# Mask products of 450 columns for 512, with whole-chunk factors built from two half-chunk factors

## The chip, the cores and the metric

The kernel runs on one core of one Trainium2 chip. The metric is the device time of one execution in microseconds (us), lower is better. Where several runs were made, the median is given. The trace is that of one profiled execution.

## The reference, cut to what matters

`x` is (2, 1024, 256). A routed mixture of 8 experts feeds a linear-attention layer of the RWKV-6 kind; its output is added to `x`; the sum goes through a second mixture (16 experts, two chosen for each token) and is added again. What the change touches is the recurrence in the middle:

```python
def step(S, inputs):
    rt, kt, vt, wt = inputs
    kv = kt[..., :, None] * vt[..., None, :]
    y = jnp.einsum('bhi,bhij->bhj', rt, S + u[None, :, :, None] * kv)
    S = wt[..., :, None] * S + kv
    return (S, y)
...
w = jnp.exp(-jnp.exp(ww)).reshape(b, t, H, HEAD)
y = _wkv6(r, k, v, w, time_faaaa)
```

A later token sees an earlier one's key and value through the product of all decays `w` between them. The product is an exponential of a sum of rates, `exp(-sum(rate))`, one for each of the 256 channels.

## The kernel before, in words

Each sequence of 1024 tokens is cut into 8 chunks of `CH = 128`. Within a chunk, pairs of tokens are taken level by level (`LEVELS = 7`): at level l a block of 2^l keys meets the block of 2^l rows behind it, so that each decay product splits into a factor for the key (from the key to the border between the blocks) and one for the row. Level 0 needs no factor; each of the six others has 64 keys and 64 rows. Between chunks a state is carried, which needs two more sets of factors: for each key the decay from it to the chunk's end, for each row that from the chunk's beginning to it, and the decay over the whole chunk.

All sums of rates come from TensorE. `masks(n, part)` (line 1157) multiplies a 128x128 tile of rates by a constant matrix of zeros and ones, `span[:, side, :]`, where side 0 is for keys (`left`) and side 1 for rows (`right`). Before the change `span` has 4 x 128 = 512 columns for a side: 6 x 64 for the levels, and from `FULL = 384` on 128 for the whole chunk. `q` numbers four tiles of a chunk (two halves of the channels, two sequences), so there are 8 chunks x 2 sides x 4 = 64 mask products. One fp32 product is two matmul records in the trace. The products alternate between two PSUM tiles `pm`, and a product waits until ScalarE has taken what was in its tile two products ago.

`factors(n, part)` on ScalarE (line 1359) turns each product into `exp(-sum)` in the tiles `wkv_left` or `wkv_right`. On VectorE `left_keys(c)` multiplies the keys of chunk c by them: `decay` (L1530), the whole-chunk keys `kfull` (L1531, L1532), and the six levels `kq` (L1536); it then signals `kq_ready`. `right_rows(c)` does the rows: `rfull` (L1548) and the six levels `rd` (L1550); it then signals `right_ready`. ScalarE's `put_apart(c, part)` spreads `rd` into `wkv_rp` (L1372, L1377), in two parts, each of which signals `spread_ready`; without these, TensorE's `weigh` can't begin the chunk.

The work is a loop of passes written out by hand, the same `for n in range(FIRST, NT)` on each engine, n from -5 to 15, one pass for one tile of 128 tokens of one of the two sequences:

- TensorE: `weigh(n+1, 0)` and `weigh(n+1, 1)` (L1179, 16 records), `masks(n, 0)` (4 records), `turn_yn(n-2)` (L1188), `weigh(n+1, 2)` and `weigh(n+1, 3)` (12 records), `project(n-2)` (L1194), `turn_x(n-3)` (L1204), `masks(n, 1)` (4 records), `turn_keys(n)` (L1226), `router` and `hidden` (L1211, L1216), `outputs(n)` (L1235 to L1247).
- ScalarE: every odd pass from 1 on `put_apart((n+1)//2, 1)`; then `normed` (L1415), `factors(n, 0)`, `columns` (L1397), `x_columns` (L1406), `choose_wide(n+1)` (L1389), `factors(n, 1)`, `keys(n)` (L1435), and in every even pass from 0 on `put_apart(n//2+1, 0)`.
- VectorE: `tokens` (L1642), `choose(n+1, 0)` and `choose(n+1, 1)` (L1569), `moments(n-1)` (L1597 to L1620), `choose(n+1, 2)`, in odd passes `bonus_rows` (L1558) and `right_rows`, `residual` (L1625), in even passes `left_keys`.
- GpSimd: twelve small steps of an inverse root for each tile (L1497 to L1501).

Odd passes make the masks of a `left` side, even ones those of a `right` side, in passes -5 to 10; passes 11 to 15 have none. In passes 1 and on, an odd pass n begins `weigh` of a new chunk's first tile (n+1 is even), which waits for `spread_ready` of the even pass before it.

GpSimd fills `span` at the kernel's start, and then waits for the router (lines 124 to 148).

Of the kernel before, what the change touches and what calls it, by code (L numbers as in the profile page):

```python
# [9 lines left out]
ALU = mybir.AluOpType  # L10
ACT = mybir.ActivationFunctionType
AX = mybir.AxisListType

P = 128
B, SEQ, D = 2, 1024, 256
# [11 lines left out]
CH = 128  # L27
LEVELS = 7
LN_EPS = 0.00064
RATE_MAX = 200.0  # L30
ROOT_MAGIC = 0x5F3759DF


def slots_for(experts):


    return 2 * N // P + experts - 1
# [7 lines left out]
def front(nc, d, t, prefetch):  # L45

    with ExitStack() as ctx:
# [11 lines left out]
        WIDTH = NT * E1  # L59
        FULL = [P, NT, E1]  # L60
        xT, w1, w3, w2 = (sb(n, shape) for n, shape in (
# [49 lines left out]
        @block.gpsimd  # L111
        def _(pool):
            nc.gpsimd.memset(t["zero"][:], 0.0).then_inc(zeroed, 1)
            nc.gpsimd.memset(t["pick"][:], 1.0).then_inc(mask_step, 1)
            for l in range(LEVELS):
                m = 1 << l
                view = t["pick"][:, l, :].rearrange("p (n m) -> p n m", m=m)

                for q, (mult, pat, base) in enumerate(((1, -2 * m, 0), (-1, 2 * m, m - 1))):
                    pool.wait_ge(mask_step, 2 * l + q + 1)  # L120
                    nc.gpsimd.affine_select(out=view, in_=view, compare_op=ALU.is_ge, fill=0.0, base=base,
                                            pattern=[[pat, CH // 2 // m], [0, m]],
                                            channel_multiplier=mult).then_inc(mask_step, 1)
            nc.gpsimd.memset(t["span"][:], 1.0).then_inc(mask_step, 1)
            steps = 2 * LEVELS + 2

            def bound(view, base, mult, pattern):
                nonlocal steps
                pool.wait_ge(mask_step, steps)
                nc.gpsimd.affine_select(out=view, in_=view, compare_op=ALU.is_ge, fill=0.0, base=base, pattern=pattern,  # L130
                                        channel_multiplier=mult).then_inc(mask_step, 1)
                steps += 1

            for l in range(1, LEVELS):
                m, blocks = 1 << l, CH // 2 // (1 << l)
                at = slice((l - 1) * (CH // 2), l * (CH // 2))
                keys, rows = (t["span"][:, side, at].rearrange("p (n m) -> p n m", m=m) for side in range(2))
                bound(keys, -1, 1, [[-2 * m, blocks], [-1, m]])
                bound(keys, m - 1, -1, [[2 * m, blocks], [0, m]])
                bound(rows, -m, 1, [[-2 * m, blocks], [0, m]])  # L140
                bound(rows, m - 1, -1, [[2 * m, blocks], [1, m]])
            first = (LEVELS - 1) * (CH // 2)
            bound(t["span"][:, 0, first:first + CH - 1], -1, 1, [[-1, CH - 1]])
            bound(t["span"][:, 1, first:first + CH], -1, -1, [[1, CH]])
            pool.wait_ge(cleared, 16)
            pool.wait_ge(x_in, 16)
            pool.wait_ge(places_ready, 1)
            for tt in range(NT):
                for k in range(2):
                    pool.indirect_dma_start(d["rows1"], bass.IndirectOffsetOnAxis(t["a_row"][:, k, tt:tt + 1], 0),  # L150
                                            t["x_tok"][:, tt, :], None).then_inc(rows_out, 16)
            pool.wait_ge(mask_step, steps)
            pool.wait_ge(rows_out, 32 * NT)
# [824 lines left out]
def recurrence(nc, d, t, ctx):  # L978

    NJ = SEQ // CH  # L980
    Q = KC * B
    COLS = Q * CH
    HALF = CH // 2
    FULL = (LEVELS - 1) * HALF
    UNITS = ((0, 1), (2, 3), (4,), (5, 6))
    BATCHES = ((0, 9), (9, 14), (14, NT))
    FIRST, END = -5, NT + 3
# [18 lines left out]
    pick, span = t["pick"], t["span"]  # L1006
    r, k = columns_of(t["r_all"]), columns_of(t["k_all"])
    v = [t["v_all"][:, j] for j in range(NJ)]
    rate = t["rate"]
    rd = sb("rd", [P, LEVELS - 1, COLS // 2])  # L1010
    kq = [two(f"kq{l}", [P, COLS]) if l else None for l in range(LEVELS)]
    rfull, kfull = sb("rfull", [P, 3, COLS]), sb("kfull", [P, 3, COLS])
    decay = [sb(f"decay_{i}", [P, Q]) for i in range(3)]
    A = two("A", [P, HEADS, CH])
    rp = two("rp", [P, LEVELS, Q, 2, HALF])
    left, right = (sb(s, [P, Q, CH * 4]) for s in ("left", "right"))
# [8 lines left out]
    cw, own = t["cw"], t["own"]  # L1025
# [26 lines left out]
    pm = [ps(f"pm{i}", [P, 512]) for i in range(2)]  # L1052
# [6 lines left out]
    masks_done, exps_done = sem("masks_done"), sem("exps_done")  # L1059
    kq_ready, right_ready, spread_ready, rk_ready = sem("kq_ready"), sem("right_ready"), sem("spread_ready"), sem("rk_ready")  # L1060
# [39 lines left out]
    def by_q(buf):  # L1100
        return (buf if isinstance(buf, bass.AP) else buf[:]).rearrange("p (q x) -> p q x", q=Q)
# [23 lines left out]
    def on_tensor(pe):  # L1125
# [21 lines left out]
        def masks(n, part):  # L1147
            side = n % 2 == 0
            c = right_chunk(n) if side else left_chunk(n)
            if c is None:  # L1150
                return
            for q in (2 * part, 2 * part + 1):
                kk, b = q // B, q % B
                s = mask_no(c, side, q)
                if s >= 2:
                    pe.wait_ge(exps_done, s - 1)
                nc.tensor.matmul(pm[s % 2][:], rate[:, B * c + b, kk * P:(kk + 1) * P], span[:, side, :],  # L1157
                                 start=True, stop=True).then_inc(masks_done, 1)

        def weigh(n, u):  # L1160
# [173 lines left out]
    def on_scalar(act):  # L1334
# [13 lines left out]
        def factors(n, part):  # L1348
            side = n % 2 == 0
            c = right_chunk(n) if side else left_chunk(n)  # L1350
            if c is None:
                return
            buf = right if side else left
            for q in (2 * part, 2 * part + 1):
                s = mask_no(c, side, q)
                act.wait_ge(masks_done, s + 1)
                if q == 0 and c:
                    act.wait_ge(right_ready if side else kq_ready, c)
                nc.scalar.activation(buf[:, q, :], pm[s % 2][:], ACT.Exp, scale=-1.0).then_inc(exps_done, 1)  # L1359

        def put_apart(c, part):
            if not 0 <= c < NJ:
# [143 lines left out]
    def on_vector(dve):  # L1506
# [15 lines left out]
        def left_keys(c):  # L1522
            if not 0 <= c < NJ:
                return
            par = c % 2
            dve.wait_ge(exps_done, mask_no(c, 0, 3) + 1)
            if c >= 3:
                dve.wait_ge(y_done, 2 * c - 4)
            whole, own = by_q(kfull[:, c % 3]), by_q(k[c])
            nc.vector.tensor_copy(decay[c % 3][:], left[:, :, 4 * CH - 1])  # L1530
            nc.vector.tensor_copy(whole[:, :, CH - 1:CH], own[:, :, CH - 1:CH])  # L1531
            nc.vector.tensor_tensor(whole[:, :, 0:CH - 1], own[:, :, 0:CH - 1], left[:, :, FULL:FULL + CH - 1], ALU.mult)  # L1532
            if c >= 2:
                dve.wait_ge(weights_done, 4 * (2 * c - 2))
            for l in range(1, LEVELS):
                last = nc.vector.tensor_tensor(level_view(kq[l][par][:], l, 0), level_view(k[c], l, 0),  # L1536
                                               level_factors(left, l), ALU.mult)
            last.then_inc(kq_ready, 1)

        def right_rows(c):  # L1540
            if not 0 <= c < NJ:
                return
            dve.wait_ge(exps_done, mask_no(c, 1, 3) + 1)
            if c:
                dve.wait_ge(spread_ready, 2 * c)
            if c >= 3:
                dve.wait_ge(y_done, 2 * c - 4)
            nc.vector.tensor_tensor(by_q(rfull[:, c % 3]), by_q(r[c]), right[:, :, FULL:FULL + CH], ALU.mult)  # L1548
            for l in range(1, LEVELS):
                last = nc.vector.tensor_tensor(rd[:, l - 1].rearrange("p (q n m) -> p q n m", q=Q, m=1 << l), level_view(r[c], l, 1),  # L1550
                                               level_factors(right, l), ALU.mult)
            last.then_inc(right_ready, 1)

        def bonus_rows(c):
            if not 0 <= c < NJ:
# [187 lines left out]
        for l in range(1, LEVELS):  # L1743
            last = nc.vector.memset(half(kq[l][0][:], 1 << l, 1), 0.0)
# [3 lines left out]
        for n in range(FIRST, NT):  # L1748
# [21 lines left out]
            if n % 2 == 0:  # L1770
                left_keys(n // 2 + 2)
# [79 lines left out]
def program(nc, d, out):  # L1851
    with ExitStack() as ctx:
        def sb(name, shape, dt=F32):
            return ctx.enter_context(nc.sbuf_tensor(name, shape, dt))

        def sem(name):
# [23 lines left out]
            "b_dest": sb("b_dest", [P, S2 + RING2], U32), "pad_no": sb("pad_no", [P, S2]),  # L1880

            "x_tok": sb("x_tok", [P, NT, D]), "acc": sb("acc", [P, NT, D]),
            "pick": sb("pick", [P, LEVELS, CH // 2]), "span": sb("span", [P, 2, 4 * CH]),
            "vec": sb("vec", [P, 9 * KC]),
        }

# [15 lines left out]
        own = t["own"] = {"logits": sb("b_logits", [P, NT, E2]), "top": sb("b_top", [P, NT]), "second": sb("b_second", [P, NT])}  # L1902
# [101 lines left out]
```

## Time and profile before

| what | value |
|---|---|
| median of 3 runs | 966.64 us (965.88 to 968.21) |
| the profiled execution's own time | 973.86 us |
| its span, first to last instruction | 972.2 us |
| TensorE busy | 849.1 us, 87% |
| VectorE busy | 402.2 us, 41% |
| ScalarE busy | 300.7 us, 31% |
| GpSimd busy | 253.2 us, 26% |
| mean granted TensorE clock | 0.929 of full speed |
| recurrence with masks (passes -5 to 10) | 330.7 to 496.6 us |

"Busy" is the union of an engine's instructions; a matmul record's duration includes its way through the array, so that records of a dense stream overlap. In the chain of work each piece counts only from where the one before it ended; what it gives a piece is the spacing of the stream. PE is TensorE, PEld its weight loads, DVE VectorE, ACT ScalarE and POOL GpSimd.

### The profile page before, as it was taken

How to read it: one execution, taken by the hardware profiler on the slowest of the kernel's cores; microseconds unless marked ns; L12 is line 12 of the kernel's file. 1: busy time of each engine (PE TensorE's matmuls, PEld its weight loads, DVE VectorE, ACT ScalarE, POOL GpSimd, SP SyncE). 2: the span in 40 equal slices, each digit the busy share in tenths (PEclk: the TensorE clock that was granted, in tenths of full speed). 3: DMA queues.
4: the chain of work that ended last, by engine and by line, in shares of the span. 5: the costliest groups of instructions: out<-in, count | busy, mean ns of one | idle time of the engine just before them, and what ended most of it. 6: DMA issues, size and time to landing. Idle time of an engine off the chain costs nothing.

```text
span 972.2 us, 15044 instructions
## 1 busy us (share of the span) xinstructions
PE 849.1 (87%) x4805; PEld 680.7 (70%) x4805; DVE 402.2 (41%) x1191; ACT 300.7 (31%) x803; POOL 253.2 (26%) x478
## 2 busy tenths in 40 slices
PE   5999899938899889999988754999999999999990
PEld 3655698823445447777777644999999999999980
DVE  0364244325876456788888761111111111111115
ACT  1101122101222365666655331322322232232220
POOL 7037122255300201222222301223222322322210
PEclk9999799965899999999999856999999999999995
DMA  7535399942100200000000008999999999899937
GB/s 269 180 107 186 98 305 357 349 146 71 43 1 0 67 1 1 6 12 12 12 12 12 17 11 291 351 350 330 336 337 342 326 347 350 324 337 338 328 133 265
DMA packets 74978, 178.94 MB, mean 184 GB/s; under 512 B 17731, under 2 KB 44694, under 8 KB 62774
## 3 DMA queue, kind: packets, MB, share of 16 engines
q1 hardware_dynamic: 61542, 148.91, 43.3%
q0 software_dynamic: 9456, 25.83, 7.5%
q10 hardware_dynamic: 3936, 3.68, 1.2%
q8 instruction: 20, 0.33, 0.1%
q14 instruction: 24, 0.20, 0.1%
HBM read 153.61 MB, written 24.77 MB: 183 GB/s over the span
## 4 chain that ended last, share of the span: by engine, by line
PE 41%; DMA 10%; DVE 8%; issue 3%; ACT 2%; POOL 1%; SPq 0%; DVEq 0%; POOLq 0%; ACTq 0%
PE b_yp L511 14%; PE b_hp L502 10%; DMA b_xr<-tokens,b_token 8%; PE wkv_pm L1157 4%; PE wkv_pa L1179 4%; PE wkv_pz L1194 1%; DVE wkv_A L1569 1%; PE b_tp L491 1%; PE wkv_pf L1216 1%; PE wkv_py L1239 1%; DMA b_bb<-in_b 1%; DMA both<-picked 1%; POOL picked L602 1%; PE wkv_pk L1247 1%; DVE wkv_left L1690 1%
## 5 line engine op out<-in xcount | busy, mean ns | idle before, releaser
L502 PEld LDWEIGHTS b_hp<-b_xT,b_wa 128*128 128x128 f32 x1504 | 177.4, 194 | 6.8 <-issue 3.5
L502 PE MATMUL b_hp<-b_xT,b_wa 128*128 128x128 f32 x1504 | 177.9, 277 | 3.9 <-DMA b_bb<-in_b 3.3
L541 ACT ACTIVATE b_hT<-b_hp,b_ba 128x128 f32<-128x128 f32 x376 | 102.3, 383 | 252.3 <-PE b_hp L502 252.3
L511 PE MATMUL b_yp<-b_wb,b_hT 128*128 128x256 f32 x752 | 169.9, 379 | 0.0
L511 PEld LDWEIGHTS b_yp<-b_wb,b_hT 128*128 128x128 f32 x752 | 139.3, 190 | 17.0
L602 POOL DMA_INDIRECT picked<-b_yo,b_dest x47 | 46.8, 996 | 256.8 <-DVE b_token L571 230.9
L552 DVE COPY b_xT<-b_tp 128x256 f32<-128x256 f32 x47 | 20.0, 425 | 168.2 <-PE b_tp L491 168.2
L561 DVE TENSOR_TENSOR b_yo<-b_yp,b_bb 128x256 f32<-128x256 f32 x47 | 20.0, 425 | 146.7 <-PE b_yp L511 146.7
L1157 PE MATMUL wkv_pm<-span,rate 128*128 128x512 f32 x128 | 61.9, 613 | 4.8 <-ACT wkv_left L1359 3.3
L1569 DVE COPY_PREDICATED wkv_A<-pick,wkv_pa 128x256 f32<-128x256 int32 x80 | 44.1, 551 | 34.0 <-PE wkv_pa L1179 31.9
L608 POOL DMA_INDIRECT b_xr<-tokens,b_token x47 | 45.2, 963 | 43.0 <-DVE b_token L571 29.0
L1497 POOL TENSOR_TENSOR wkv_newton<-wkv_seed 128x4 f32<-128x4 f32 x48 | 11.0, 229 | 155.6 <-DVE wkv_seed L1620 153.1
L1179 PE MATMUL wkv_pa<-wkv_rp,wkv_kq 128*128 128x128 f32 x384 | 50.5, 283 | 0.2 <-DVE wkv_A L1569 0.2
L1179 PEld LDWEIGHTS wkv_pa<-wkv_rp,wkv_kq 128*128 128x128 f32 x384 | 48.1, 200 | 1.8 <-issue 1.4
L502 PEld LDWEIGHTS a_hp<-a_xT,a_wa 128*128 128x128 f32 x312 | 42.1, 201 | 10.3 <-issue 4.0
L502 PE MATMUL a_hp<-a_xT,a_wa 128*128 128x128 f32 x312 | 44.5, 289 | 4.4 <-DMA a_wb<-in_W2e 3.1
L150 POOL DMA_INDIRECT rows<-x_tok,a_row x32 | 31.2, 974 | 50.2 <-DVEq L336 40.8
L595 POOL DMA_DIRECT2D outs<-a_yo x39 | 21.1, 542 | 76.9 <-DVE a_yo L559 76.9
L900 POOL DMA_INDIRECT gb<-outs,a_row x32 | 33.3, 1040 | 29.2 <-DVE res L924 18.8
L511 PE MATMUL a_yp<-a_wb,a_hT 128*128 128x256 f32 x156 | 40.9, 386 | 0.0
L1157 PEld LDWEIGHTS wkv_pm<-span,rate 128*128 128x128 f32 x128 | 22.2, 196 | 26.2 <-issue 15.0
L538 ACT ACTIVATE a_hT<-a_hp 128x256 f32<-128x256 f32 x39 | 15.0, 384 | 58.0 <-PE a_hp L502 58.0
(287 smaller groups left out, 1264.6 us busy)
## 6 DMA issues: line engine op xcount, KB each, us to landing
b_wa<-in_W SPq DMA_DIRECT2D x47, 1024.0 KB
b_wb<-in_W SPq DMA_DIRECT2D x47, 1024.0 KB
a_wa<-in_W1e SPq DMA_DIRECT2D x39, 256.0 KB, 3.6
a_wb<-in_W2e SPq DMA_DIRECT2D x39, 256.0 KB, 4.5
b_bb<-in_b SPq DMA_DIRECT2D x47, 128.0 KB
rows<-zero SPq DMA_DIRECT2D x1, 4992.0 KB, 28.0
a_xr<-rows SPq DMA_DIRECT2D x39, 128.0 KB, 4.0
outs<-a_yo POOLq DMA_DIRECT2D x39, 128.0 KB, 4.1
```

Source lines behind the costliest of these rows:

```text
L150: pool.indirect_dma_start(d["rows1"], bass.IndirectOffsetOnAxis(t["a_row"][:, k, tt:tt + 1], 0), t["x_tok"][:, tt, :], None).then_inc(rows ...
L502: last = nc.tensor.matmul(hp[b % 2][:, c // 4, c % 4, :], wa[b][:, k, c * P:(c + 1) * P], xT[b][:, k, :], start=(k == 0), stop=(k == KC - 1))
L511: last = nc.tensor.matmul(yp[b % 2][:, 0:D], hT[b][:, c, :], wb[b][:, c, :], start=(c == 0), stop=(c == C - 1))
L541: last = nc.scalar.activation(hT[b][:, c, :], hp[b % 2][:, c // 4, c % 4, :], ACT.Relu, bias=ba[b][:, c:c + 1])
L552: nc.vector.tensor_copy(xT[b][:].rearrange("p k n -> p (k n)"), tp[0][:, 0:D]).then_inc(xT_ready, 1)
L595: pool.dma_start(outs[bass.ds(s, 1), :, :].rearrange("s p c -> (s p) c"), yo[b][:]).then_inc(stored[b], 16)
L602: pool.indirect_dma_start(outs, bass.IndirectOffsetOnAxis(dest[b][:, 0:1], 0), yo[b][:], None).then_inc(stored[b], 16)
L608: pool.indirect_dma_start(xr[b][:], None, d["tokens2"], bass.IndirectOffsetOnAxis(token[b][:, 0:1], 0)).then_inc(rows_in[b], 16)
L900: pool.indirect_dma_start(gb[q][:, k, :], None, d["outs1"], bass.IndirectOffsetOnAxis(t["a_row"][:, k, tile:tile + 1], 0)).then_inc(got[q] ...
L1157: nc.tensor.matmul(pm[s % 2][:], rate[:, B * c + b, kk * P:(kk + 1) * P], span[:, side, :], start=True, stop=True).then_inc(masks_done, 1)
L1179: last = nc.tensor.matmul(pa[u % 2][:, place_l, c * CH:(c + 1) * CH], keys, rp[par][:, l, c * B + b].rearrange("p h n -> p (h n)"), start= ...
L1569: ins = nc.vector.copy_predicated(A[b][:].rearrange("p h (n s m) -> p h n s m", s=2, m=m)[:, :, :, 1, :], pick[:, l, :].bitcast(I32).rearr ...
```

## The change

The mask matrix has 450 columns in place of 512: 6 x 64 for the levels, 64 for a half chunk, and two more. For keys, the 64 columns from `FULL` on now hold the sums for keys 63 to 126 only, that is from the middle of the chunk to its end; column 448 is the sum over the whole chunk (for `decay`). For rows they hold the sums for rows 0 to 63, and column 448 is the sum over the first half. The other half of the chunk is a product of two factors: keys 0 to 63 are taken from level 6, which has multiplied them by the decay to the chunk's middle, times the decay over the second half; rows 64 to 127 likewise from level 6 times the decay over the first half.

```diff
+WIDE = (LEVELS - 1) * (CH // 2) + CH // 2 + 2
...
-                nc.tensor.matmul(pm[s % 2][:], rate[:, B * c + b, kk * P:(kk + 1) * P], span[:, side, :],
+                nc.tensor.matmul(pm[s % 2][:, 0:WIDE], rate[:, B * c + b, kk * P:(kk + 1) * P], span[:, side, :],
...
-                nc.scalar.activation(buf[:, q, :], pm[s % 2][:], ACT.Exp, scale=-1.0).then_inc(exps_done, 1)
+                nc.scalar.activation(buf[:, q, 0:WIDE], pm[s % 2][:, 0:WIDE], ACT.Exp, scale=-1.0).then_inc(exps_done, 1)
...
-            nc.vector.tensor_tensor(whole[:, :, 0:CH - 1], own[:, :, 0:CH - 1], left[:, :, FULL:FULL + CH - 1], ALU.mult)
+            nc.vector.tensor_tensor(whole[:, :, HALF:CH - 1], own[:, :, HALF:CH - 1], left[:, :, FULL + 1:FULL + HALF], ALU.mult)
             if c >= 2:
                 dve.wait_ge(weights_done, 4 * (2 * c - 2))
-            for l in range(1, LEVELS):
+            for l in range(LEVELS - 1, 0, -1):
                 last = nc.vector.tensor_tensor(level_view(kq[l][par][:], l, 0), level_view(k[c], l, 0),
                                                level_factors(left, l), ALU.mult)
-            last.then_inc(kq_ready, 1)
+                if l == LEVELS - 1:
+                    first_half = count(last)
+            need(first_half)
+            nc.vector.tensor_tensor(whole[:, :, 0:HALF], by_q(kq[LEVELS - 1][par])[:, :, 0:HALF],
+                                    left[:, :, FULL:FULL + 1].to_broadcast([P, Q, HALF]), ALU.mult).then_inc(kq_ready, 1)
...
-            nc.vector.tensor_tensor(by_q(rfull[:, c % 3]), by_q(r[c]), right[:, :, FULL:FULL + CH], ALU.mult)
-            for l in range(1, LEVELS):
+            whole = by_q(rfull[:, c % 3])
+            nc.vector.tensor_tensor(whole[:, :, 0:HALF], by_q(r[c])[:, :, 0:HALF], right[:, :, FULL:FULL + HALF], ALU.mult)
+            for l in range(LEVELS - 1, 0, -1):
                 last = nc.vector.tensor_tensor(rd[:, l - 1].rearrange("p (q n m) -> p q n m", q=Q, m=1 << l), level_view(r[c], l, 1),
                                                level_factors(right, l), ALU.mult)
-            last.then_inc(right_ready, 1)
+                if l == LEVELS - 1:
+                    second_half = count(last)
+            need(second_half)
+            nc.vector.tensor_tensor(whole[:, :, HALF:CH], rd[:, LEVELS - 2].rearrange("p (q x) -> p q x", q=Q),
+                                    right[:, :, ACROSS:ACROSS + 1].to_broadcast([P, Q, HALF]), ALU.mult).then_inc(right_ready, 1)
```

`count` lets an instruction add one to VectorE's own counter, `need` waits for it. The two `bound` calls that cut `span` into its whole-chunk part are narrowed to match.

On VectorE, in pass 0, `left_keys(2)` stands like this before the change (the last row is the `choose` behind it):

```order
L1530 COPY wkv_decay<-wkv_left 128x4 [waits wkv_exps_done]
L1531 COPY wkv_kfull<-k_all 128x4
L1532 TENSOR_TENSOR wkv_kfull<-k_all,wkv_left 128x4x127
L1536 TENSOR_TENSOR wkv_kq_0<-k_all,wkv_left 128x128x2 [waits wkv_weights_done]
L1536 TENSOR_TENSOR wkv_kq_0<-k_all,wkv_left 128x64x4
L1536 TENSOR_TENSOR wkv_kq_0<-k_all,wkv_left 128x32x8
L1536 TENSOR_TENSOR wkv_kq_0<-k_all,wkv_left 128x16x16
L1536 TENSOR_TENSOR wkv_kq_0<-k_all,wkv_left 128x8x32
L1536 TENSOR_TENSOR wkv_kq_0<-k_all,wkv_left 128x4x64
L1569 COPY_PREDICATED wkv_A<-pick,wkv_pa 128x256 [waits wkv_y_done,wkv_weights_done]
```

and like this after it:

```order
L1534 COPY wkv_decay<-wkv_left 128x4 [waits wkv_exps_done]
L1535 COPY wkv_kfull<-k_all 128x4
L1536 TENSOR_TENSOR wkv_kfull<-k_all,wkv_left 128x4x63
L1540 TENSOR_TENSOR wkv_kq_0<-k_all,wkv_left 128x4x64 [waits wkv_weights_done]
L1540 TENSOR_TENSOR wkv_kq_0<-k_all,wkv_left 128x8x32
L1540 TENSOR_TENSOR wkv_kq_0<-k_all,wkv_left 128x16x16
L1540 TENSOR_TENSOR wkv_kq_0<-k_all,wkv_left 128x32x8
L1540 TENSOR_TENSOR wkv_kq_0<-k_all,wkv_left 128x64x4
L1540 TENSOR_TENSOR wkv_kq_0<-k_all,wkv_left 128x128x2
L1545 TENSOR_TENSOR wkv_kfull<-wkv_kq_0,wkv_left 128x4x64 [waits wkv_dve_step]
L1582 COPY_PREDICATED wkv_A<-pick,wkv_pa 128x256 [waits wkv_y_done,wkv_weights_done]
```

One instruction of 4 x 127 elements has become one of 4 x 63 and one of 4 x 64, the latter behind the levels, which run from 6 down to 1.

On TensorE, in pass 3, the stretch from the middle of the pass on stands like this before the change:

```order
L1194 MATMUL wkv_pz<-wkv_wo,wkv_ynT 128x256
L1204 MATMUL wkv_pf<-ident,x_tok 128x128 [waits wkv_o_taken]
L1204 MATMUL wkv_pf<-ident,x_tok 128x128
L1157 MATMUL wkv_pm<-span,rate 128x512 [waits wkv_exps_done] x2
L1226 MATMUL wkv_pk<-ident,wkv_kfull 128x128 [waits wkv_state_ready,wkv_y_taken]
```

After it, in the same place, only the width differs (and lines have moved by four):

```order
L1198 MATMUL wkv_pz<-wkv_wo,wkv_ynT 128x256
L1208 MATMUL wkv_pf<-ident,x_tok 128x128 [waits wkv_o_taken]
L1208 MATMUL wkv_pf<-ident,x_tok 128x128
L1161 MATMUL wkv_pm<-span,rate 128x450 [waits wkv_exps_done] x2
L1230 MATMUL wkv_pk<-ident,wkv_kfull 128x128 [waits wkv_state_ready,wkv_y_taken]
```

No instruction of TensorE or ScalarE has moved to another place.

## Rows read from the trace of the kernel before

**Rows 1.** Windows: us, busy and instructions of each engine, granted clock, DMA share, GB/s

```profile
410.00:420.00 10.00, 10.00 (x65) 7.82 (x64) 7.70 (x31) 4.61 (x13) 1.74 (x7) 1.00 0.04 13
```

**Rows 2.** Groups of instructions by line and form: busy us, mean ns | idle before

```profile
L1157 PE MATMUL wkv_pm<-span,rate 128*128 128x512 f32 x128 | 61.9, 613 | 4.8 <-ACT wkv_left L1359 3.3 <-PEq L696 1.5
```

**Rows 3.** Chain of waits, 422 to 461 us: start, length, piece

```profile
423.28 0.56 issue
423.83 2.02 PE wkv_pa L1179 x16
425.86 1.72 PE wkv_pm L1157 x4
427.79 1.34 PE wkv_pa L1179 x12
435.80 1.79 PE wkv_pa L1179 x16
...
447.52 0.57 issue
448.09 2.02 PE wkv_pa L1179 x16
...
460.05 1.79 PE wkv_pa L1179 x16
```

**Rows 4.** Timeline of VectorE in the even pass 6: start, length, work, [idle before]

```profile
436.73 2.43 DVE L1569 COPY_PREDICATED wkv_A<-pick,wkv_pa 128x256 f32<-128x256 int32 x4 [1.30 <-PE wkv_pa L1179]
...
442.80 0.43 DVE L1569 COPY_PREDICATED wkv_A<-pick,wkv_pa 128x256 f32<-128x256 int32 x1
...
443.61 0.68 DVE L1532 TENSOR_TENSOR wkv_kfull<-k_all,wkv_left 128x508 f32<-128x508 f32 x1
444.21 2.10 DVE L1536 TENSOR_TENSOR wkv_kq<-k_all,wkv_left 128x256 f32<-128x256 f32 x6
446.22 0.41 DVE L1642 TENSOR_TENSOR wkv_hl<-wkv_pf,wkv_u_row 128x256 f32<-128x256 f32 x1
```

**Rows 5.** Timeline of ScalarE, passes 5 and 6

```profile
427.61 0.60 ACT L1359 ACTIVATE wkv_left<-wkv_pm 128x512 f32<-128x512 f32 x1 [0.22 <-PE wkv_pm L1157]
428.11 0.81 ACT L1397 ACTIVATE wkv_ynT<-wkv_pz,vec 128x128 f32<-128x128 f32 x2
...
443.33 0.94 ACT L1389 ACTIVATE wkv_A<-wkv_pa 32x128 f32<-32x128 f32 x3 [0.86 <-DVE wkv_A L1569]
444.17 1.06 ACT L1359 ACTIVATE wkv_right<-wkv_pm 128x512 f32<-128x512 f32 x2
445.12 0.38 ACT L1435 ACTIVATE wkv_kt<-wkv_pk 128x256 f32<-128x256 f32 x1
445.39 0.90 ACT L1372 ACTIVATE wkv_rp<-r_all 64x256 f32<-64x256 f32 x2
446.30 3.41 ACT L1377 ACTIVATE wkv_rp<-wkv_rd 64x768 f32<-64x768 f32 x4
```

**Rows 6.** Chain of waits, passes -3 to 3

```profile
346.83 7.28 PE wkv_pm L1157 x12
...
359.45 1.98 PE wkv_pm L1157 x4
...
373.08 1.02 issue
...
396.54 1.43 issue
397.97 3.65 PE wkv_pa L1179 x16
```

**Rows 7.** Windows, TensorE alone: us, busy (instructions), granted clock, DMA share, GB/s

```profile
372.00:376.00 4.00, 2.98 (x27) 1.00 0.00 0
...
398.00:400.00 2.00, 2.00 (x9) 0.50 0.00 0
```

**Rows 8.** Timeline of VectorE, passes 11 and 12

```profile
508.07 2.40 DVE L1569 COPY_PREDICATED wkv_A<-pick,wkv_pa 128x256 f32<-128x256 int32 x4
```

More of the change, by code:

```diff
@@ L142, in _ @@
             first = (LEVELS - 1) * (CH // 2)
-            bound(t["span"][:, 0, first:first + CH - 1], -1, 1, [[-1, CH - 1]])
-            bound(t["span"][:, 1, first:first + CH], -1, -1, [[1, CH]])
+            half = CH // 2
+            bound(t["span"][:, 0, first:first + half], -half, 1, [[-1, half]])
+            bound(t["span"][:, 1, first:first + half + 1], -1, -1, [[1, half + 1]])
             pool.wait_ge(cleared, 16)
@@ L984, in recurrence @@
     FULL = (LEVELS - 1) * HALF
+    ACROSS, WHOLE = FULL + HALF, FULL + HALF
     UNITS = ((0, 1), (2, 3), (4,), (5, 6))
@@ L1529, in left_keys @@
             whole, own = by_q(kfull[:, c % 3]), by_q(k[c])
-            nc.vector.tensor_copy(decay[c % 3][:], left[:, :, 4 * CH - 1])
+            nc.vector.tensor_copy(decay[c % 3][:], left[:, :, WHOLE])
             nc.vector.tensor_copy(whole[:, :, CH - 1:CH], own[:, :, CH - 1:CH])
-            nc.vector.tensor_tensor(whole[:, :, 0:CH - 1], own[:, :, 0:CH - 1], left[:, :, FULL:FULL + CH - 1], ALU.mult)
+            nc.vector.tensor_tensor(whole[:, :, HALF:CH - 1], own[:, :, HALF:CH - 1], left[:, :, FULL + 1:FULL + HALF], ALU.mult)
             if c >= 2:
                 dve.wait_ge(weights_done, 4 * (2 * c - 2))
-            for l in range(1, LEVELS):
+            for l in range(LEVELS - 1, 0, -1):
                 last = nc.vector.tensor_tensor(level_view(kq[l][par][:], l, 0), level_view(k[c], l, 0),
                                                level_factors(left, l), ALU.mult)
-            last.then_inc(kq_ready, 1)
+                if l == LEVELS - 1:
[3 more added lines that the diff above has]
+                                    left[:, :, FULL:FULL + 1].to_broadcast([P, Q, HALF]), ALU.mult).then_inc(kq_ready, 1)
         def right_rows(c):
@@ L1882, in program @@
             "x_tok": sb("x_tok", [P, NT, D]), "acc": sb("acc", [P, NT, D]),
-            "pick": sb("pick", [P, LEVELS, CH // 2]), "span": sb("span", [P, 2, 4 * CH]),
+            "pick": sb("pick", [P, LEVELS, CH // 2]), "span": sb("span", [P, 2, WIDE]),
             "vec": sb("vec", [P, 9 * KC]),
```

## The prediction, written before the changed kernel ran

> **What bounds the kernel now.** I began with the windows of ten microseconds through the recurrence, since all that is changed lies there. TensorE is busy for 10.00 of 10 us at full clock, VectorE 7.70 and ScalarE 4.61 [rows 1]. That looks like a stage bound by TensorE, in which every column less is time less. The groups say what the masks are worth: 128 records of 512 columns, 61.9 us of busy time [rows 2]; a stream of four takes 1.72 us [rows 3], so 0.43 us for one.
>
> The chain of waits says that TensorE is the bound only every other pass. Odd pass 5 runs from 423.83 to 435.80, 11.97 us, with no gap. Even pass 6 runs from 435.80 to 448.09, 12.29 us, and ends in 0.57 us called "issue", as pass 4 does in 0.56 us [rows 3]: TensorE's own work is 11.72 us long. What it waits for is seen on the other engines. In pass 6 VectorE begins `choose` at 436.73, after the first product of `weigh`, runs `moments` and ends `choose(n+1, 2)` at 442.80 + 0.43 = 443.23 [rows 4]. ScalarE, idle for 0.86 us until then, starts `choose_wide` at 443.33, then two exponentials, `keys`, two copies of L1372 and the first two of the four of L1377: 446.30 + 3.41/2 = 448.00 [rows 5]. That is `spread_ready`, and TensorE starts 0.09 us later. No mask product is in this chain; two exponentials are.
>
> **The change, part by part.**
>
> *Mask products.* 62 of 512 columns go from each of 128 records. By the stream's 0.43 us a record loses 0.43 x 62/512 = 0.052 us; all together 6.7 us of TensorE. A pass with masks has eight records: 0.41 us.
>
> *Exponentials.* An activation of 512 columns takes 0.60 us, one of 256 takes 0.38 us [rows 5]: 0.86 ns a column, so 62 columns are 0.05 us each.
>
> *VectorE.* 508 elements go as one instruction that frees the engine after 0.60 us (443.61 to 444.21), six of 256 elements take 2.01 us (444.21 to 446.22), 0.335 us each [rows 4]. Two instructions of 252 and 256 elements for one of 508 cost 2 x 0.335 - 0.60 = 0.07 us, 16 times: 1.1 us of VectorE. The factor that is read again and again through a step of zero stands in no row of the trace shown; I take it at the price of any multiplication of 256 elements, with the bounds at nothing and at 0.60 us, as if it were one of 508. `need` waits for an instruction that stands five others (1.7 us) ahead and should find it done. Turning the order of the levels costs nothing, since the reader waits for the last in either case. Here a rule weighs against the change. Rows 4 show 0.07 us for a split because instructions overlap. The Trainium skill ("VectorE: DVE Perf Modes", section on the TRN2 errata) gives an fp32 multiplication (N+151)/0.96 ns and asks for operands of at least 512 elements, since each instruction pays a fixed part; by its figure, without overlap, a split would be 0.16 us instead of 0.07, and the estimate below would be about 0.3 us worse. I go by the rows.
>
> *What is on the path, pass by pass.*
> - Odd passes 3, 5, 7, 9: TensorE's work is the length: 4 x 0.41 = 1.65 us. Others must keep up. ScalarE ends the columns of `ynT` at 428.11 + 0.81 = 428.92, and `project` follows the twelve records that end at 427.79 + 1.34 = 429.13. Both move: the exponential ahead of `ynT` itself waited 0.22 us for a mask product [rows 3, 5] that now comes 0.21 us sooner. VectorE waits 1.30 us before the even pass's `choose` [rows 4]; with 0.41 us less of TensorE and 0.07 us more in `right_rows`, 0.8 us stay.
> - Even passes 4, 6, 8, 10: only the two exponentials of the chain shrink: 4 x 0.10 = 0.4 us. TensorE's 0.41 us turns into waiting: the gap of 0.57 us becomes 12.19 - 11.31 = 0.88 us. `left_keys` here is behind the chain, and VectorE's next `choose` comes only after `weigh` of the next pass, so its 0.07 us is hidden. If that cover were gone it would cost 0.3 us in four passes.
> - Pass 0: ends in 1.02 us of waiting [rows 6], but its `put_apart` hangs on the last mask products here (there is no `moments` yet). All 0.41 us and one exponential: 0.46 us.
> - Passes 1 and 2: governed by `moments`, `choose_wide`, exponentials; pass 2 ends in 1.43 us of waiting [rows 6]. 2 x 0.10 = 0.2 us.
> - Ahead of pass 0: the chain has twelve mask records in 7.28 us at 346.83 and four at 359.45 [rows 6]. At full clock they lose 0.62 and 0.21 us. Three exponentials stand between them and at their edges, 0.15 us. `left_keys(0)` and `right_rows(0)`, ahead of the first `put_apart`, add 2 x 0.07 = 0.14 us. Sum 0.84 us.
> - Pass 11: `right_rows(7)` delays VectorE by 0.07 us, and `choose` at 508.07 starts with no idle time before it [rows 8]. It costs 0.07 us.
> - GpSimd's work on `span` is at the start of the kernel, where it then waits for the router. Nothing.
>
> Sum: 1.65 + 0.4 + 0.46 + 0.2 + 0.84 - 0.07 = 3.5 us. Of 6.7 us taken from TensorE about half arrives. Against the profiled execution this is 973.86 - 3.5 = 970.4 us (its span is 972.2 us, 1.7 us lie around it). That execution is 7.2 us above the median of the runs; I take the difference as the same for both kernels and forecast 966.64 - 3.5 = 963.1 us.
>
> **The rivals.**
>
> *All of it arrives.* The even passes would have to be shortened by TensorE as well. For it speaks only that their gap is small, 0.57 us. Against it, the chain through VectorE and ScalarE adds up to within 0.1 us of TensorE's start. It would give 966.64 - 6.7 = 959.9 us.
>
> *Less arrives.* In the odd passes ScalarE's `ynT` or VectorE's new instruction takes over. The margin of `ynT` is 0.2 us by rows 3 and 5, so if it stays where it is now, each odd pass keeps only 0.2 us; that is 0.8 us less. If the multiplication with the repeated factor costs 0.60 us, the three on the path add 3 x 0.26 = 0.8 us more. Together 3.5 - 1.6 = 1.9 us: 964.7 us. A trace where odd passes are shorter by 0.2 us only would be its sign.
>
> *TensorE's clock falls, and it gets slower.* After the wait of 1.43 us at the end of pass 2, the granted clock was 0.50, 1.2 GHz, and the sixteen records of `weigh` took 3.65 us instead of 2.02 [rows 3, 6, 7]: 1.6 us lost, in an odd pass, where TensorE's time counts in full. After the wait of 1.02 us in pass 0 the clock stayed at 1.00 [rows 6, 7]. The change makes the waits of four even passes 0.88 us, which is nearer. If all four and pass 0 tip over, 5 x 1.6 = 8 us are lost against 3.5 gained: 971.1 us. It decides from the third fall on. The Trainium skill ("TensorE: Matmul & The Clock Gate", section "What's actually happening") says that the gate follows how busy TensorE has been; rows 7 agree, and this change makes it less busy. Against: 0.88 us is still under the 1.02 us that did no harm.
>
> *It is nothing.* The falls that exist now land differently, with one of 1.6 us more, and the terms together are 0.8 us too high: 3.5 - 1.6 - 0.8 = 1.1 us, 965.5 us.
>
> **How the numbers follow.** Forecast (about 3.5 us, give or take 1): 0.50. All of it: 0.12. Less arrives: 0.20. Clock: 0.08. Nothing: 0.10. A measurement of this kernel can tell about 0.3%, 2.9 us, from no change, so faster means below 963.7 us. Of the forecast's 0.50 some 0.40 lie below that, all of the first rival, and a little of the last: 0.54. Slower than 969.5 us is most of the clock's case: 0.07. The rest, 0.39, is the same. The range goes from all of it, 959.9, to the clock falling once or twice more with less arriving, 966.8.
>
> **What would show it.** The mask records in streams of four at 1.51 us for 1.72. Odd passes near 11.56 us for 11.97, even ones near 12.19 for 12.29, with a wait near 0.88 us at their end. Exponentials of 0.55 us. VectorE's busy time about 1 us up. No new stretch of low clock between 404 and 497 us. If even passes shrink as odd ones do, or a new fall of the clock shows there, the prediction is wrong.

## The result, and the profile after

The changed kernel is faster: 960.74 us (median of 7, 958.33 to 972.26) against 968.21 us (median of 7) of the kernel before on the same chip, a ratio of 0.9940 (0.9911 to 0.9968) over all runs. Two later measurements of the same code gave 0.9943 (0.9915 to 0.9970) and 0.9962 (0.9932 to 0.9991). By the ratios that is 4 to 6 us less, against 3.5 us forecast; the first two medians alone lie 7.5 us apart. The profiled execution again is no typical one: it took 972.26 us, with a span of 970.6 us and a mean granted clock of 0.917.

Groups by line and form in the changed kernel answer to [rows 2] (busy us, mean ns, idle before):

```profile
L1161 PE MATMUL wkv_pm<-span,rate 128*128 128x450 f32 x128 | 57.7, 583 | 2.1 <-PEq L699 1.5 <-ACT wkv_left L1363 0.6
L1363 ACT ACTIVATE wkv_right<-wkv_pm 128x450 f32<-128x450 f32 x32 | 16.8, 540 | 14.1 <-PE wkv_pm L1161 13.9
```

Busy time of the mask products falls by 4.2 us only, as some of them ran at low clock here. The chain of waits, passes 5 and 6, answers to [rows 3] (start, length, piece):

```profile
423.60 0.92 issue
424.52 2.02 PE wkv_pa L1183 x16
426.54 1.51 PE wkv_pm L1161 x4
...
428.27 1.34 PE wkv_pa L1183 x12
...
436.01 1.79 PE wkv_pa L1183 x16
...
447.27 0.92 issue
448.19 2.02 PE wkv_pa L1183 x16
```

Four mask records stream in 1.51 us for 1.72. Odd pass 5 is 436.01 - 424.52 = 11.49 us (11.97 before), even pass 6 is 12.18 us (12.29 before), and its wait has grown from 0.57 to 0.92 us. ScalarE in pass 6 answers to [rows 5]:

```profile
443.53 0.93 ACT L1393 ACTIVATE wkv_A<-wkv_pa 32x128 f32<-32x128 f32 x3 [1.12 <-DVE wkv_A L1582]
444.37 0.96 ACT L1363 ACTIVATE wkv_right<-wkv_pm 128x450 f32<-128x450 f32 x2
445.22 0.38 ACT L1439 ACTIVATE wkv_kt<-wkv_pk 128x256 f32<-128x256 f32 x1
445.48 0.90 ACT L1376 ACTIVATE wkv_rp<-r_all 64x256 f32<-64x256 f32 x2
446.39 3.42 ACT L1381 ACTIVATE wkv_rp<-wkv_rd 64x768 f32<-64x768 f32 x4
```

It is the same chain with two exponentials of 0.96 us for 1.06 us. It ends at 446.39 + 3.42/2 = 448.10, and TensorE starts 0.09 us later. On VectorE, which answers to [rows 4], the wait ahead of the even pass's `choose` is down from 1.30 to 0.78 us, and the new instruction (L1545) takes what any of 256 elements takes:

```profile
436.94 2.42 DVE L1582 COPY_PREDICATED wkv_A<-pick,wkv_pa 128x256 f32<-128x256 int32 x4 [0.78 <-PE wkv_pa L1183]
...
444.15 2.09 DVE L1540 TENSOR_TENSOR wkv_kq<-k_all,wkv_left 128x256 f32<-128x256 f32 x6
446.16 0.41 DVE L1545 TENSOR_TENSOR wkv_kfull<-wkv_kq,wkv_left 128x256 f32<-128x256 f32 x1
446.50 0.41 DVE L1655 TENSOR_TENSOR wkv_hl<-wkv_pf,wkv_u_row 128x256 f32<-128x256 f32 x1
```

Ahead of pass 0 the chain is another one than in [rows 6]:

```profile
336.48 5.38 DMA cw_br<-in_br
341.91 1.44 PE wkv_py L1134 x8
343.35 3.44 PE wkv_pk L1139 x16
346.78 9.42 PE wkv_pm L1161 x16
```

The first mask products end sooner, so TensorE waits longer for the load of what `condition_rows` reads (2.14 us for 1.20), its clock falls there (granted clock 0.50 for 10.2 us, against 3.4 us in the stretch before pass 0 of the kernel before), and the masks of passes -3 and -2 run partly at 1.2 GHz.

### The profile page after: what moved, and what is told of

The parts are those of the page before. It is cut to its first block, busy times and chain, and to the rows that moved or that the text cites. A ratio compares the mean times of both kernels' runs of the same rounds, so it can differ in the third digit from the quotient of the medians.

```text
span 970.6 us, 15060 instructions
## 1 busy us (share of the span) xinstructions
PE 850.2 (88%) x4805; PEld 686.3 (71%) x4805; DVE 403.3 (42%) x1207; ACT 296.8 (31%) x803; POOL 250.2 (26%) x478
## 4 chain that ended last, share of the span: by engine, by line
PE 44%; DMA 8%; DVE 8%; issue 3%; POOL 1%; ACT 1%; SPq 1%; DVEq 0%; POOLq 0%; ACTq 0%
PE b_yp L514 15%; PE b_hp L505 13%; DMA b_xr<-tokens,b_token 6%; PE wkv_pm L1161 4%; PE wkv_pa L1183 4%; DVE wkv_A L1582 1%; PE wkv_pz L1198 1%; PE b_tp L494 1%; PE wkv_pf L1220 1%; DMA b_bb<-in_b 1%; PE wkv_py L1243 1%; DVE sum L676 1%; PE wkv_pk L1251 1%; POOL picked L605 1%; DVE sum L681 1%
## 5 line engine op out<-in xcount | busy, mean ns | idle before, releaser
L505 PEld LDWEIGHTS b_hp<-b_xT,b_wa 128*128 128x128 f32 x1504 | 180.2, 197 | 6.9 <-issue 3.6
L505 PE MATMUL b_hp<-b_xT,b_wa 128*128 128x128 f32 x1504 | 180.9, 280 | 3.8 <-DMA b_bb<-in_b 3.1
L1161 PE MATMUL wkv_pm<-span,rate 128*128 128x450 f32 x128 | 57.7, 583 | 2.1 <-PEq L699 1.5
L903 POOL DMA_INDIRECT gb<-outs,a_row x32 | 32.8, 1024 | 28.8 <-DVE res L927 18.1
L1161 PEld LDWEIGHTS wkv_pm<-span,rate 128*128 128x128 f32 x128 | 23.3, 204 | 20.8 <-issue 13.3
L174 PE MATMUL hp<-xT,w 128*128 128x512 f32 x64 | 33.3, 646 | 0.0
```

Of the source, the lines that this page charges most:

```text
L174: last = nc.tensor.matmul(o[:, c % 2, :], w[:, k, c * P:(c + 1) * P], xT[:, k, g * GT * P:(g + 1) * GT * P], start=(k == 0), stop=(k == KC ...
L505: last = nc.tensor.matmul(hp[b % 2][:, c // 4, c % 4, :], wa[b][:, k, c * P:(c + 1) * P], xT[b][:, k, :], start=(k == 0), stop=(k == KC - 1))
L903: pool.indirect_dma_start(gb[q][:, k, :], None, d["outs1"], bass.IndirectOffsetOnAxis(t["a_row"][:, k, tile:tile + 1], 0)).then_inc(got[q] ...
L1161: nc.tensor.matmul(pm[s % 2][:, 0:WIDE], rate[:, B * c + b, kk * P:(kk + 1) * P], span[:, side, :], start=True, stop=True).then_inc(masks_ ...
```

## The experiments

The theory: TensorE bounds odd passes, ScalarE's end of `put_apart` bounds even ones; VectorE's new instructions are hidden. The rivals: something outside the passes (addresses, VectorE's new order) brings 2 us of the gain; the masks count in every pass; the extra instructions cost. I read two stretches in each trace: M, from the first mask record to the first `weigh` of pass 0, and Q, from there to the first `weigh` of pass 11. Kernels measured together shared their runs of the kernel before. Half-clock time is the time in which the granted clock was 0.50, that is 1.2 GHz.

**The changed kernel again** (no edit).

> The changed kernel as it is, once more, to size the gain. By the theory of the prediction (odd passes lose 0.4 us or so, even passes only 0.1 us, and nothing happens outside the passes) it is 3.5 us under the kernel before. By the rival, that about 2 us more come from outside the masks' passes (another place of the tiles in memory, or transfers that run otherwise), it is 5.8 us under it, as the first result says. Passes 5 and 6 again 11.5 and 12.2 us long.

Measured: 0.9943 (0.9915 to 0.9970). Passes 5 and 6: 11.49 and 12.17 us. But Q is 127.58 us, where the first profile of the changed kernel had 129.93 (before: 132.77). The difference is in pass 3: 11.48 us for 14.30, as the clock did not fall ahead of it here, while passes 1 and 2 took 0.5 us more. The gain is not the same from trace to trace.

**VectorE's new code alone.**

```diff
-WIDE = (LEVELS - 1) * (CH // 2) + CH // 2 + 2
+WIDE = 4 * CH
```

> VectorE's new code alone: masks and exponentials keep 512 columns, and every tile its old place. By the theory VectorE gets 1.1 us more of work, of which 0.2 us lie on the path: odd passes stay at 11.97 us, even ones at 12.29, the time within 0.5 us of the kernel before. If the instruction with the repeated factor is slow (0.60 us), VectorE's time grows by 5 us and the path by 1 us. By the rival that the new code itself brings something (the levels in reverse order free a tile sooner), it is 1 to 2 us faster than before.

Measured: 0.9976 (0.9948 to 1.0004). Q is 132.74 us, M 33.1, both those of the kernel before. The chain in passes 5 and 6:

```profile
419.59 0.57 issue
420.16 2.02 PE wkv_pa L1183 x16
...
432.12 1.79 PE wkv_pa L1183 x16
...
443.83 0.55 issue
444.38 2.02 PE wkv_pa L1183 x16
```

11.96 and 12.26 us. In these passes the new code neither costs nor brings anything. Where VectorE is on the path it costs what was forecast: ahead of pass 0, from the first multiplication for `kfull` to the end of `right_rows(0)`, VectorE takes 5.36 us for 5.23, and passes 11 and 12 take 21.91 us for 21.83. Together that is 0.2 us, too little to be seen in the time. The 0.2% by which the time is lower has no place in these stretches, and its interval holds 1.

**The narrow masks alone**, VectorE with its old instructions. The lines are VectorE's part against the kernel before. The whole-chunk factors that it multiplies by are no longer the right ones, so its decays between chunks are wrong.

```diff
-            nc.vector.tensor_tensor(whole[:, :, 0:CH - 1], own[:, :, 0:CH - 1], left[:, :, FULL:FULL + CH - 1], ALU.mult)
+            nc.vector.tensor_tensor(whole[:, :, 0:CH - 1], own[:, :, 0:CH - 1], left[:, :, FULL - HALF:FULL + HALF - 1], ALU.mult)
...
-            nc.vector.tensor_tensor(by_q(rfull[:, c % 3]), by_q(r[c]), right[:, :, FULL:FULL + CH], ALU.mult)
+            nc.vector.tensor_tensor(by_q(rfull[:, c % 3]), by_q(r[c]), right[:, :, FULL - HALF:FULL + HALF], ALU.mult)
```

> The narrow masks and exponentials alone. VectorE keeps its old instructions in number, size and order, and reads its whole-chunk factors from 127 or 128 of the columns that exist, so the recurrence is computed with wrong factors between chunks. By the theory 3.7 us under the kernel before, odd passes 11.5 us, even ones 12.2, and 0.1 to 0.3 us from the changed kernel. By the rival that VectorE's extra instructions eat a part of the gain, it is 1 us or more under the changed kernel.

Measured: 0.9945 (0.9915 to 0.9975), as the changed kernel measured together with it (962.48 and 962.39 us). The whole gain that can be measured is that of the narrow products and exponentials; the 0.2 us of VectorE's extra instructions are below what the time can show.

**Two copies moved out of the chain**, in the changed kernel: `first_level` holds the two copies of L1376 (L1372 in the kernel before).

```diff
+        def first_level(c):
...
                 x_columns(n - 3)
+            if n >= 0 and n % 2 == 0:
+                first_level(n // 2 + 1)
             choose_wide(n + 1)
             factors(n, 1)
```

> The changed kernel, with ScalarE's two copies of level 0 (0.88 us) moved from the end of the even pass to ahead of choose_wide, where ScalarE waits for VectorE for about 0.9 us. By the theory an even pass is held up by VectorE, choose_wide, two exponentials, keys and put_apart, so it gets 0.9 us shorter: 12.2 to 11.3 us, the wait at its end goes from 0.92 to about 0.1 us, seven even passes (0 to 12) give 5 to 6 us, and the kernel is about 9 us under the one before. By the rival, that TensorE waits there for something else or is itself the bound, even passes stay at 12.2 us and the time is that of the changed kernel.

Measured: 953.27 us against 962.39 us of the changed kernel measured together with it, ratio to the kernel before 0.9838 (0.9800 to 0.9877). ScalarE, then the chain, in passes 5 to 7:

```profile
432.58 0.87 ACT L1373 ACTIVATE wkv_rp<-r_all 64x256 f32<-64x256 f32 x2
433.80 0.93 ACT L1402 ACTIVATE wkv_A<-wkv_pa 32x128 f32<-32x128 f32 x3 [0.34 <-DVE wkv_A L1593]
```

```profile
414.65 0.15 issue
414.80 2.02 PE wkv_pa L1183 x16
...
426.29 1.79 PE wkv_pa L1183 x16
...
437.54 0.14 issue
437.68 2.02 PE wkv_pa L1183 x16
```

The even pass is 437.68 - 426.29 = 11.39 us for 12.18, its wait 0.14 us for 0.92. So `put_apart` ended last there, and nothing else held TensorE for more than 0.14 us. Q is 123.44 us, 9.3 us under the kernel before, and 5.2 us under those traces of the changed kernel that have the same half-clock time (3.4 us). Pass 12 gained another 0.7 us. Together that is the 5 to 6 us expected of the move. The time, though, fell by 15 us or so (11.9 to 19.4) under the kernel before, where 9 us were expected; 3 to 6 us of that lie outside M and Q, 0.7 us of them in pass 12, and I can't place the rest.

**The same in the kernel before.**

> The kernel before (512 columns) with ScalarE's two copies of level 0 moved ahead of choose_wide. By the theory TensorE's own work of 11.72 us then bounds an even pass, so it falls from 12.29 to about 11.8 us, the wait at its end of 0.57 us is gone, and the kernel is 3 to 4 us under the one before. Against hoist_after it shows what the narrow masks are worth when TensorE bounds every pass: odd passes 11.96 against 11.49 us, even ones 11.75 against 11.4, about 6 us in all, where they were worth 3 us in the passes of the kernel as it is. By the rival (the narrow masks always bring what they bring, whatever ends the even pass) the difference of the two hoisted kernels is the same as of the two plain ones, 3 us in passes 0 to 10.

Measured: 0.9929 (0.9902 to 0.9956), about 7 us, twice what was expected. Even passes are 11.72 us, where 11.75 to 11.8 were expected (pass 6 is 436.23 - 424.51):

```profile
412.75 1.82 PE wkv_pa L1179 x16
...
424.51 1.79 PE wkv_pa L1179 x16
```

Q is 125.70 us. The part that was not expected: the clock did not fall at all in passes 1 to 3. The wait at the end of pass 2 had shrunk from 1.43 to 1.00 us; that this is why is not shown, as in the kernel `both` below a fall followed a wait of 1.06 us at the same place. Passes 4 to 10 took 82.15 us here and 80.11 us in hoist_after, 2.0 us apart, where the kernels without the move are 85.02 - 83.18 = 1.8 us apart. By the expected lengths it would have been 3 x 0.47 + 4 x 0.35 = 2.8 us. The chain of an even pass is still 0.14 us longer than TensorE's work in hoist_after, which then also pays a fresh start (2.02 for 1.82 us) in the odd pass behind it. The whole times, each against the kernel before that was measured with it, are further apart than the passes: 0.9838 and 0.9929, or 9 us, where 6 were expected. Since hoist_after has a gain outside M and Q that can't be placed, that is no proof. So the masks' full worth was not shown; that the chain hides a part of it in even passes rests on exp_only and hoist_after.

**Narrow exponentials, wide products.**

```diff
-WIDE = (LEVELS - 1) * (CH // 2) + CH // 2 + 2
+WIDE = 4 * CH
...
-                nc.scalar.activation(buf[:, q, 0:WIDE], pm[s % 2][:, 0:WIDE], ACT.Exp, scale=-1.0).then_inc(exps_done, 1)
+                nc.scalar.activation(buf[:, q, 0:450], pm[s % 2][:, 0:450], ACT.Exp, scale=-1.0).then_inc(exps_done, 1)
```

> Exponentials of 450 columns, but mask products of 512, with VectorE's new code and every tile in its old place. By the theory even passes go to 12.2 us as in the changed kernel (they have only the exponentials in their chain), with a wait of about 0.45 us at their end, and odd passes stay at 11.97 us. By the rival (the mask products shorten even passes too) even passes stay at 12.29 us.

Measured, one trace:

```profile
436.97 2.02 PE wkv_pa L1183 x16
...
448.88 1.79 PE wkv_pa L1183 x16
...
460.55 0.51 issue
461.05 2.02 PE wkv_pa L1183 x16
```

The odd pass is 11.91 us, the even one 461.05 - 448.88 = 12.17 us, that of the changed kernel, with products of 512 columns. What an even pass gains comes from the exponentials alone; the 0.41 us of products are worth nothing there. Q says the same: it is 130.69 us here and 128.60 us in the traces of the changed kernel with the same half-clock time (3.4 us). The difference is 2.1 us, five times 0.41 us, for pass 0 and the four odd passes from 3 to 9. One thing was not expected: odd passes are 0.05 us shorter here, though their products are the old ones. It lies in `project`, 0.90 us for 0.96; more on this under "Odd passes" below.

**Old addresses.** The tile `span` keeps its 1024 elements, so no tile behind it moves.

```diff
-"span": sb("span", [P, 2, WIDE])
+"span": sb("span", [P, 2, 4 * CH])[:, :, 0:WIDE]
```

> The changed kernel with a span tile of the old size, of which 450 columns a side are used, so that every tile behind it keeps its old address. By the theory nothing changes against the changed kernel: 5 us under the kernel before, passes of 11.49 and 12.18 us. By the rival that 2 us of the gain come from the shifted addresses, it is 3 to 3.5 us under the kernel before.

Measured: 0.9934 (0.9910 to 0.9958). That is 6 us less with every tile in its old place, and passes of 11.49 and 12.17 us. No part of the gain comes from the addresses.

**condition_rows later**, on top of hoist_after.

```diff
-            if n == -3:
-                condition_rows()
...
             masks(n, 0)
+            if n == -3:
+                condition_rows()
```

> hoist_after, and condition_rows on TensorE moved from ahead of the first two mask products of pass -3 to behind them. In the changed kernel TensorE waits 1.7 to 2.4 us there for the load of its operands, and the clock falls before the masks of pass -3. By the theory that this wait is one that the narrow masks have made longer, the two products (1.5 us) fill it: the wait is 0.2 to 0.9 us, the stretch from the first mask product to pass 0 goes from 30.7 us to about 29 us, and the kernel is 1 to 2 us under hoist_after. By the rival (ScalarE's put_apart of chunk 0 ends last in any case) the stretch keeps its length and the time is that of hoist_after.

Measured: 0.9866 (0.9833 to 0.9899), not under hoist_after. TensorE in passes -5 to -2 (idle time in brackets):

```profile
327.07 8.38 PE L1161 MATMUL wkv_pm<-span,rate 128*128 128x450 f32 x20 [1.47 <-PEq L699]
335.58 1.05 PE L1134 MATMUL wkv_py<-cw_cond_col,wkv_kfull 128*128 128x2 f32 x8
336.50 1.94 PE L1139 MATMUL wkv_pk<-cw_wr,wkv_rfull 128*128 128x16 f32 x16
343.26 6.68 PE L1161 MATMUL wkv_pm<-span,rate 128*128 128x450 f32 x12 [4.83 <-ACT wkv_left L1363]
```

The wait for the load is gone, and a wait of 4.83 us for the exponential that stands behind `put_apart` on ScalarE has taken its place. M is 32.3 us, and 30.7 us in hoist_after; as M is 30.7 and 33.1 us in two traces of one and the same code (after_third and after_look), that says no more than that it didn't get shorter. It fits the rival, that chunk 0's spreading ends last anyway. So do same_place and after_look: there TensorE didn't wait for the load either, and M is 33.1 us.

**The kernel before against itself** (no edit).

> The kernel before against itself: what a measurement of this kernel makes of no change. If chance in where the clock falls and in how the early stages run makes 2 us, the ratio is off 1 by up to 0.3%. If it is within 0.1% of 1, the 5 to 6 us measured for the change are 2 us more than the passes show, and something steady is missing.

Measured: 1.0006 (0.9977 to 1.0034). An interval of 0.3% to each side is what this kernel allows, and the centre is within 0.1% of 1. By the expectation this means that the 5 to 6 us of the first measurements are not chance, and that the 3.5 us of the sum lack something. The table further down looks for it. Q is 132.72 us, M 34.5 us.

**Further traces** (no edit).

> One more profile of the kernel before. By the theory that TensorE's clock falls at both ends of pass 2 whenever passes 1 and 2 have their old length, the stretch from pass 0 to pass 11 is 132.8 us again, with two falls. By the rival (where the clock falls is chance) it is another number, by 1.5 us for each fall more or less; passes 4 to 10 take 85.0 us in any case.

> One more profile of the changed kernel. By the theory of steady falls pass 0 to pass 11 has one fall and takes 127.6 to 129.9 us; by the rival it has none to two. Passes 4 to 10 take 83.2 us in any case.

> The changed kernel timed a third time, for the size of the gain: 3.5 us (ratio 0.9964) by the sum of the prediction, 5.5 us (0.9943) if the two results so far hold. One more profile of it, as in after_look.

Measured: 965.49 us, 957.29 us, and a ratio of 0.9962 (0.9932 to 0.9991). TensorE's windows through passes 1 to 3, first of the kernel before, then of the changed one (us, busy, clock, DMA share, GB/s):

```profile
376.00:384.00 8.00, 6.80 (x36) 0.79 0.00 0
384.00:392.00 8.00, 6.98 (x45) 1.00 0.00 1
392.00:400.00 8.00, 7.59 (x38) 0.79 0.00 0
```

```profile
372.00:380.00 8.00, 6.47 (x46) 1.00 0.00 1
380.00:388.00 8.00, 5.79 (x35) 0.90 0.00 0
388.00:396.00 8.00, 8.00 (x42) 0.88 0.00 0
```

There are two falls before, one in each window of 0.79, and one in after_look, from 386.4 to 389.8 us, which two windows share. after_third has two, at 19.5 and 33.2 us from the start of pass 0. So the theory of steady falls holds for the kernel before (Q 132.69 us, as expected) and not for the changed one, for which it asked for one fall. All traces of kernels without the moved copies, except exp_only:

| kernel | M | half-clock time in M | Q | half-clock time in Q |
|---|---|---|---|---|
| before, before_twin, before_look, dve_only | 33.1, 34.5, 33.1, 33.1 | 3.4, 6.8, 3.4, 3.4 | 132.77, 132.72, 132.69, 132.74 | 6.8 us each |
| after, narrow_only, after_third | 32.6, 30.6, 30.7 | 10.2, 6.8, 6.8 | 129.93, 129.81, 129.79 | 6.8 us each |
| again, same_place, after_look | 32.8, 33.1, 33.1 | 10.2, 13.7, 13.7 | 127.58, 128.60, 128.59 | 3.4 us each |

With the same half-clock time Q is 132.73 - 129.84 = 2.9 us shorter. (In `after` the 6.8 us are one long fall in place of two.) In three traces of six one fall is absent, and it is 4.1 to 5.2 us shorter. In M it is the other way round: the changed kernel has 3.4 to 10.2 us more half-clock time there than the kernel before has in three of its four traces. M and Q together have 10.2 us of it before (13.7 in before_twin) and 13.7 to 17.1 us after. M and Q together are 165.8 us long before (167.2 in before_twin) and 161.2 us on the mean of the six, 4.6 us less, which meets the measured 4 to 6. Whether such a share of absent falls holds over many executions was not tried; each trace is one.

## Why the prediction was right, and where it was not

- *Mask products*: 0.21 us less for four records, as forecast (1.51 for 1.72).
- *Exponentials*: 0.54 us for 0.60, 0.10 us for two in a row; as forecast.
- *Odd passes*: 0.48 us less, where 0.41 was forecast. The margin of 0.2 us for `ynT` was misread, and was not there. The forecast took `project` to begin at 429.13 in the kernel before, where the chain puts it. But its first weight load begins right behind the end of `ynT` at 428.92:

```profile
428.96 0.51 PEld L1194 LDWEIGHTS wkv_pz<-wkv_wo,wkv_ynT 128*128 128x128 f32 x3
```

  TensorE lost 0.1 us there: the first two products of `project` begin 0.32 us apart, the others 0.215. Now that the exponential ahead of `ynT` is 0.05 us shorter, it loses half of that: 2.47 us for 2.52 from the start of the twelve `weigh` records to the masks, and 0.05 us in exp_only too, with the old products.
- *Even passes*: 12.18 us, wait 0.92 us, forecast 12.19 and 0.88. Passes 4 to 10 gained 85.02 - 83.18 = 1.84 us, forecast 1.64. exp_only and hoist_after showed the cause: the chain ends with `put_apart`, and of what became narrower only exponentials are in it.
- *Pass 0*: 10.29 to 9.83 us, the 0.46 forecast.
- *VectorE*: 402.2 to 403.3 us busy, 1.1 as forecast (0.6 in dve_only). It is 0.13 us on the path ahead of pass 0, where 0.14 were forecast, and nothing in passes 4 to 10. The repeated factor costs no more than any other. By the formula of the Trainium skill ("VectorE: DVE Perf Modes", section on the TRN2 errata), taken without overlap, 16 splits would cost an estimated 2.5 us of VectorE. The trace agrees with the formula for the duration of one instruction (256 elements: 0.42 us by the formula, 0.41 us in the rows; 508: 0.69 and 0.68 us), and does not agree with the sum without overlap: 0.6 to 1.1 us were measured. In the rows the next instruction starts after 0.335 and 0.60 us, so the price of a split was 0.07 us, as the prediction took it from there.
- *Pass 11*: from `weigh` of pass 11 to that of pass 13, 21.83 us became 21.89, the 0.07 us of `right_rows(7)`.
- *Ahead of pass 0*, the step that failed: "At full clock they lose 0.62 and 0.21 us", 0.84 us with the other two terms of the stretch. I had taken ScalarE to release these masks and the clock to fall where it fell before, 17.0 us ahead of pass 0. In four traces of six (after, narrow_only, after_third, again) the load ahead of `condition_rows`, whose landing doesn't hang on the masks, took over, and the clock fell 21.3 to 23.6 us ahead of pass 0, for 6.8 to 10.2 us. In same_place and after_look ScalarE still released them, but the clock was low at the first masks already and again from 22.5 us ahead of pass 0. M gained anything from 0 to 2.5 us, 1.0 on the mean (33.1 to 32.15). That the mean is near 0.84 is luck. What sets where the clock falls here stays open.
- *Passes 1 and 2*, the other term that was mis-sized: forecast 0.2 us with the clock as it was. Passes 1 to 3 took 37.46 us before; with the 0.41 us of pass 3, 36.85 us was forecast. They took 36.92 us in the first trace and 34.60 us in again. The mean of Q over the six traces is 129.05 us, 3.7 us less than before, and 0.8 us of that is the clock.
- *The rivals*: "All of it arrives" fell with the even passes. "Less arrives" had no sign. "TensorE's clock falls" did not happen: no fall follows the waits of 0.92 us in any of the six traces that have them. Within Q the clock moved the result the other way.

So the direction, the mechanism of odd and even passes and the share that even passes swallow were right. The sum for Q with the clock as it was (2.9 us against 2.7 forecast) was too. What was missing is that the falls of the clock move when the early stages change. It is not that there are fewer: M and Q together have 13.7 to 17.1 us of half-clock time, and had 10.2 us in three traces of four before. One fall leaves Q in three traces of six, and the added low clock in M costs less than the narrow products gain there, or just as much (M is 33.1 us in same_place and after_look, as before). That low clock in M is cheap because TensorE waits there anyway is likely, but not shown.

## What to carry to other kernels

Where passes alternate, read the wait at the end of each kind before pricing a saving: 0.57 us of "issue" said that TensorE's 0.41 us would buy nothing in half of the passes. Moving 0.88 us of copies on ScalarE bought about 9 us in the changed kernel (962.39 to 953.27), more than the narrow products and exponentials did, and in the kernel before about as much as they did (0.9929 and 0.9940). A copy that a consumer needs late but whose input is old belongs in front of a wait, not behind it. Split an instruction on an engine with slack without fear if instructions overlap: count the spacing in the stream, not the duration.

## What the runs showed of the hardware

- In the kernel before TensorE's clock fell to 1.2 GHz (granted clock 0.50) around waits of 1.2 and 1.4 us at the ends of passes 1 and 2. It didn't after the 0.92 us that close the changed kernel's even passes, nor after 0.96 to 1.02 us in pass 0. The length of one wait doesn't decide alone: 1.5 us at the end of pass 1 were followed by a fall in again, narrow_only and after_third and by none in after, same_place and after_look; 1.35 us in pass 12 by one in after_third, which made pass 13 0.56 us longer, and by none in the eight other traces of the table that have it.
- Four traces of kernels with the old pass lengths have both falls of passes 1 to 3 at the same places, 20.5 and 34.1 to 34.2 us from the start of pass 0, and Q within 0.08 us. With the new lengths the places differ from trace to trace of the same code: one or two falls, at 19.5 to 20.8 and 31.4 to 33.3 us.
- An instruction of 256 fp32 elements on VectorE lasts 0.41 us, but six follow each other in 2.01 us; two of them cost 0.07 us more than one of 508.
